# Another order of the second matrix product in the last steps, with a third buffer and two borrowed banks

## The edit

- In step 63 the closing matmuls of tile 58 go ahead of the opening ones of tile 59; before, they came behind. From step 64 on the opening matmuls of a tile go ahead of the closing ones of the tile before it; before, they came behind.
- From step 63 on a tile's rounded rows are turned one step earlier, between those two groups.
- `q_t` has three buffers, and the copy to it waits for the closing matmuls of tile `t-3`.
- The first half of a tile waits for the addition of the first half of the tile that had the bank (`added`), the second half for that of the second (`out_ready`); before, both waited for `out_ready`.
- Tile 61 uses the banks `ht_ps` and `lora_ps`, and so tile 63 follows tile 59 in its banks.

```diff
--- before.py
+++ after.py
@@ -124,7 +124,7 @@
         lifted = sb("lifted", [P, D])
         q = [sb(f"q{u}", [P, D], BF16) for u in range(DEEP)]
         xscale = [sb(f"xscale{u}", [P, 2]) for u in range(DEEP)]
-        q_t = [sb(f"q_t{u}", [P, KC, P], F32R) for u in range(2)]
+        q_t = [sb(f"q_t{u}", [P, KC, P], F32R) for u in range(3)]
         junk = sb("junk", [P, D], BF16)
         junk1 = sb("junk1", [P, D], BF16)
 
@@ -134,6 +134,7 @@
         qt_ps = psum("qt_ps")
 
         ffn_ps = [[psum(f"ffn_ps{u}{s}") for s in range(2)] for u in range(2)]
+        spare_ps = [ht_ps, lora_ps]
         turn_ps = [ffn_ps[c % 2][c // 2] for c in range(KC)]
 
         ids_landed, lorab_landed = sem("ids_landed"), sem("lorab_landed")
@@ -171,6 +172,15 @@
 
         def exists(t):
             return 0 <= t < TILES
+
+        def bank(t, s):
+
+
+            return spare_ps[s] if t == TILES - 3 else ffn_ps[t % 2][s]
+
+        def bank_before(t):
+
+            return None if t == TILES - 3 else t - 4 if t == TILES - 1 else t - 2
 
         def wait(eng, s, value):
 
@@ -345,8 +355,8 @@
                 if exists(t):
                     wait(act, qt_turned, t + 1)
 
-                    wait(act, both_ready[1], t - 1)
-                    act.activation(q_t[t % 2][:].rearrange("p c t -> p (c t)"), qt_ps[:], ACT.Copy).then_inc(qt_ready, 1)
+                    wait(act, both_ready[1], t - 2)
+                    act.activation(q_t[t % 3][:].rearrange("p c t -> p (c t)"), qt_ps[:], ACT.Copy).then_inc(qt_ready, 1)
                 if i == 0:
                     scale_weight(range(1))
                 if i == 1:
@@ -367,7 +377,7 @@
                     for s in range(2):
                         wait(act, first_ready[s], t + 1)
                         wait(act, ratio_ready, t + 1)
-                        act.activation(ffn_ps[t % 2][s][:], ffn_ps[t % 2][s][:], ACT.Copy, scale=ratio[t % DEEP][:, s:s + 1])\
+                        act.activation(bank(t, s)[:], bank(t, s)[:], ACT.Copy, scale=ratio[t % DEEP][:, s:s + 1])\
                            .then_inc(scaled[s], 1)
 
             def centre_weight(chunks):
@@ -407,9 +417,9 @@
                 return last
 
             def second(t, s, b, last):
-                pe.matmul(ffn_ps[t % 2][s][:], q_t[t % 2][:, b, :], wf_hi[:, b, :], start=not last, stop=False,
+                pe.matmul(bank(t, s)[:], q_t[t % 3][:, b, :], wf_hi[:, b, :], start=not last, stop=False,
                           skip_group_check=True)
-                return pe.matmul(ffn_ps[t % 2][s][:], q_t[t % 2][:, b, :], wf_lo[:, b, :], start=False, stop=last,
+                return pe.matmul(bank(t, s)[:], q_t[t % 3][:, b, :], wf_lo[:, b, :], start=False, stop=last,
                                  skip_group_check=True)
 
             def turn_a(pr):
@@ -426,6 +436,16 @@
                         if o == KC - 1:
                             last.then_inc(wf_turned, 1)
 
+            def turn_rounded(t):
+                if exists(t):
+                    wait(pe, q_ready, t + 1)
+
+                    wait(pe, qt_ready, t)
+                    for c in range(KC):
+                        cs = slice(c * P, (c + 1) * P)
+                        last = pe.matmul(qt_ps[:, cs], q[t % DEEP][:, cs], ident_b[:], start=True, stop=True)
+                    last.then_inc(qt_turned, 1)
+
             def first_blocks(t):
                 if exists(t):
 
@@ -433,8 +453,14 @@
                         pe.wait_ge(wf_lo_ready, (t + 1) * KC // 2)
                     wait(pe, qt_ready, t + 1)
 
-                    wait(pe, out_ready, t - 1)
+                    if bank_before(t) is None:
+                        pe.wait_ge(lo_ready, TILES)
+                        pe.wait_ge(h0_ready, TILES)
+                    else:
+                        wait(pe, added, bank_before(t) + 1)
                     second(t, 0, 0, False).then_inc(first_ready[0], 1)
+                    if bank_before(t) is not None:
+                        wait(pe, out_ready, bank_before(t) + 1)
                     second(t, 1, 2, False).then_inc(first_ready[1], 1)
 
             def last_blocks(t):
@@ -469,15 +495,8 @@
                     if i == 0:
                         pe.wait_ge(wa_lo_ready, KC)
                     attention(i, 1)
-                t = i - 2 - LAG
-                if exists(t):
-                    wait(pe, q_ready, t + 1)
-
-                    wait(pe, qt_ready, t)
-                    for c in range(KC):
-                        cs = slice(c * P, (c + 1) * P)
-                        last = pe.matmul(qt_ps[:, cs], q[t % DEEP][:, cs], ident_b[:], start=True, stop=True)
-                    last.then_inc(qt_turned, 1)
+                if i < TILES:
+                    turn_rounded(i - 2 - LAG)
                 t = i + 2
                 if exists(t):
 
@@ -500,11 +519,13 @@
                     turn_second(range(1, 3))
 
 
-                if i < TILES:
-                    first_blocks(i - 2 - LAG)
-                last_blocks(i - 3 - LAG)
-                if i >= TILES:
-                    first_blocks(i - 2 - LAG)
+                if i == TILES - 1:
+                    last_blocks(i - 3 - LAG)
+                first_blocks(i - 2 - LAG)
+                if i >= TILES - 1:
+                    turn_rounded(i - 1 - LAG)
+                if i != TILES - 1:
+                    last_blocks(i - 3 - LAG)
                 if i % 2 == 1 and exists(i + 3) and (i == -3 or i >= 2 + LAG):
                     turn_a((i + 3) // 2)
 
@@ -583,11 +604,11 @@
                 if exists(t):
                     wait(dve, xscale_ready, t + 1)
                     wait(dve, both_ready[0], t + 1)
-                    dve.scalar_tensor_tensor(out=h1[t % H1][:], in0=ffn_ps[t % 2][0][:], scalar=xscale[t % DEEP][:, 0:1],
+                    dve.scalar_tensor_tensor(out=h1[t % H1][:], in0=bank(t, 0)[:], scalar=xscale[t % DEEP][:, 0:1],
                                              in1=h1[t % H1][:], op0=ALU.mult, op1=ALU.add).then_inc(added, 1)
                     wait(dve, both_ready[1], t + 1)
                     wait(dve, added, t + 1)
-                    dve.scalar_tensor_tensor(out=h1[t % H1][:], in0=ffn_ps[t % 2][1][:], scalar=xscale[t % DEEP][:, 1:2],
+                    dve.scalar_tensor_tensor(out=h1[t % H1][:], in0=bank(t, 1)[:], scalar=xscale[t % DEEP][:, 1:2],
                                              in1=h1[t % H1][:], op0=ALU.mult, op1=ALU.add).then_inc(out_ready, 1)
                 if i % 2 == 0 and exists(i + 2):
                     pr = (i + 2) // 2
```

## The program it belongs to

```python
h = embed[x] + (lora_A[x] @ lora_B) * 2
h = h + layernorm(h) @ (W + delta_W).T                    # "attention"
h = h + dequant(quant_fp8(layernorm(h))) @ dequant(quant_fp8(weight)).T
# quant_fp8: blocks of 128 along a row, s = max(abs(block)) / 448, q = fp8_e4m3(block / s); dequant: q * s
```

## Baseline

| | before |
|---|---|
| median of 3 runs | 418.76 us (418.5 to 424.51) |
| the profiled execution: time, span | 417.77 us, 415.8 us |
| PE (TensorE) busy | 388.7 us, 93% |
| DVE (VectorE) busy | 374.0 us, 90% |
| ACT (ScalarE) busy | 332.8 us, 80% |
| POOL (GpSimd) busy | 347.3 us, 84% |
| chain that ended last | PE 86%, DVE 6%, ACT 3%, issue 2% |

### Its profile

One profiled execution on the slowest core, in us unless ns is written; L12 is line 12 of the kernel. 1 busy time (PEld: TensorE's weight loads), 2 busy tenths in 40 slices (PEclk: granted clock), 3 DMA queues, 4 the chain that ended last, 5 costly groups with the idle time before them and its releaser, 6 DMA issues.

```text
span 415.8 us, 7717 instructions
## 1 busy us (share of the span) xinstructions
PE 388.7 (93%) x1984; PEld 303.8 (73%) x1984; DVE 374.0 (90%) x977; ACT 332.8 (80%) x722; POOL 347.3 (84%) x365
## 2 busy tenths in 40 slices
PE   0477999999999999999999999999999999999986
PEld 0356677777787778777777777777877787777853
DVE  4697899999999999999999999999999999999895
ACT  4977888888888888888888888888888888888854
POOL 6467989998998889998999899988999899895670
PEclk9998999999999999999999999999999999999999
DMA  7611123232323232332232223323333323231112
GB/s 235 201 41 40 31 74 96 86 103 79 101 80 103 82 101 79 103 94 88 79 102 88 95 96 85 101 82 102 80 102 83 100 80 103 91 101 45 47 72 107
DMA packets 18435, 38.02 MB, mean 91 GB/s; under 512 B 3416, under 2 KB 4440, under 8 KB 18392
## 3 DMA queue, kind: packets, MB, share of 16 engines
q0 software_dynamic: 7168, 17.31, 17.3%
q1 hardware_dynamic: 11088, 19.96, 12.6%
q10 hardware_dynamic: 136, 0.26, 0.3%
HBM read 20.74 MB, written 16.78 MB: 90 GB/s over the span
## 4 chain that ended last, share of the span: by engine, by line
PE 86%; DVE 6%; ACT 3%; issue 2%; DMA 1%; POOL 1%; SPq 0%; DVEq 0%; POOLq 0%
PE y_ps L405 40%; PE ffn_ps L410 14%; PE ffn_ps L412 14%; PE ht_ps L465 6%; PE lora_ps L488 4%; PE qt_ps L479 3%; PE ht_ps L495 3%; DMA wf_in<-in_L_ffn_weight_dram 1%; ACT wf_v L290 1%; PE lora_ps L419 1%; DVE h L590 1%; DVE h L586 1%; DVE v L621 1%; ACT wa_in L376 1%; DVE bmax L602 1%
## 5 line engine op out<-in xcount | busy, mean ns | idle before, releaser
L410 PE MATMUL ffn_ps<-wf_hi,q_t 128*128 128x512 f32 x256 | 102.2, 399 | 1.9 <-DVE h L590 0.9
L412 PE MATMUL ffn_ps<-wf_lo,q_t 128*128 128x512 f32 x256 | 101.2, 395 | 0.0
L247 POOL DMA_INDIRECT base<-_L_tok_embed_weight_dram,ids x64 | 67.4, 1053 | 19.4 <-issue 19.1
L370 ACT ACTIVATE ffn_ps<-ffn_ps,ratio 128x512 f32<-128x512 f32 x128 | 78.8, 660 | 5.2 <-PE ffn_ps L412 5.2
L272 POOL TENSOR_TENSOR q<-lifted,raster 128x512 bf16<-128x512 f32 x64 | 75.1, 1174 | 5.0
L362 ACT ACTIVATE lo_t<-ht_ps 128x512 fp32r<-128x512 f32 x64 | 38.3, 598 | 51.2 <-PE ht_ps L495 51.2
L268 POOL TENSOR_TENSOR lifted<-v,raster 128x512 f32<-128x512 f32 x64 | 74.5, 1164 | 4.6 <-DVE raster L641 4.5
L240 POOL DMA_INDIRECT a_rows<-in_L_tok_lora_A_dram,ids x64 | 65.8, 1028 | 12.6 <-issue 9.0
L405 PE MATMUL y_ps<-wa_lo,hi_t 128*128 128x512 f32 x256 | 76.1, 419 | 0.0
L405 PE MATMUL y_ps<-wa_hi,hi_t 128*128 128x512 f32 x256 | 71.9, 402 | 3.8 <-DVE h L655 3.7
L405 PE MATMUL y_ps<-wa_hi,lo_t 128*128 128x512 f32 x256 | 69.8, 394 | 0.0
(11 more groups left out here) (72 smaller groups left out, 691.3 us busy)
## 6 DMA issues: line engine op xcount, KB each, us to landing
out<-h SPq DMA_DIRECT2D x64, 256.0 KB, 2.0
wf_in<-in_L_ffn_weight_dram SPq DMA_DIRECT2D x4, 256.0 KB, 5.1
wa_in<-in_L_attn_W_dram SPq DMA_DIRECT2D x4, 256.0 KB, 6.4
wd_in<-in_L_attn_delta_W_dram SPq DMA_DIRECT2D x4, 256.0 KB, 7.3
a_rows<-in_L_tok_lora_A_dram,ids POOLq DMA_INDIRECT x64, 3.0
base<-_L_tok_embed_weight_dram,ids POOLq DMA_INDIRECT x64, 3.8
lora_b<-in_L_tok_lora_B_dram ACTq DMA_DIRECT2D x1, 256.0 KB
ids_raw<-in_x_dram SPq DMA_DIRECT2D x1, 32.0 KB, 1.7
```

The source lines that it names most:

```text
L247: pool.indirect_dma_start(base[t % 4][:], None, embed, bass.IndirectOffsetOnAxis(ap=ids[:, t:t + 1], axis=0))\
L370: act.activation(ffn_ps[t % 2][s][:], ffn_ps[t % 2][s][:], ACT.Copy, scale=ratio[t % DEEP][:, s:s + 1])\
L410: pe.matmul(ffn_ps[t % 2][s][:], q_t[t % 2][:, b, :], wf_hi[:, b, :], start=not last, stop=False, skip_group_check=True)
L412: return pe.matmul(ffn_ps[t % 2][s][:], q_t[t % 2][:, b, :], wf_lo[:, b, :], start=False, stop=last, skip_group_check=True)
```

## Measured

The kernel now needs 0.56% more time.

| | before | after |
|---|---|---|
| median | 418.07 us (18 runs) | 420.51 us (18 runs) |
| ratio to before, 95% interval | | 1.0056 [1.0036, 1.0077] |
| profiled execution: time, span | 417.77, 415.8 us | 418.81, 417.0 us |
| tail: start of tile 63's attention to the end of the last addition | 393.62 to 413.21: 19.59 us | 393.22 to 414.24: 21.02 us |

The kernel became about 2.3 us slower (0.0056 x 418.07), inside the 2% and inside the range. The tail grew by 1.43 us. Ahead of it nothing grew: tile 63's attention starts 0.40 us earlier than before, and already the first matmul came 0.56 us earlier (12.18 against 12.74 us). Some executions of most kernels, the one before too, take about 6 us more, in the two that were profiled ahead of the tail; the ratios leave them out, but for that of the order alone, and those two profiles serve for their tails alone.

What follows compares the result with a forecast made beforehand. TensorE, busy 93%, was taken to bound the body, so only the tail of about 19 us could change. Its delayed openings and closing additions, ending near 414.8 instead of 413.21, were summed to 1.5 us more: 420.2 us, range 418.2 to 421.0.

Steps and rivals of the forecast that it cites:

- 1.5 us more in the last 19 us: Tail behind tile 63's attention: delays and back-to-back additions sum to 1.5 us more, 0.4%.
- delays ScalarE's queue: Step 63: tile 59 opens 0.93 us later, so ScalarE's scaling, centring and copy of tile 60 move by about 0.93 us.
- tile 59's closing matmuls, which had filled the wait for that copy: Tail: they now stand behind tile 60's opening; from there copy, matmuls and scalings loop at about 2.55 us a tile.
- the 0.85 us wait for tile 59's banks: Tail, tile 61's opening: this wait goes, so it starts at about 404.0, 0.1 us earlier.
- tile 62 waits for tile 60's banks: Tail: tile 60's closings and additions come later, delaying tile 62 by 0.3 us for its first bank, near 0.9 its second.
- The two delays: Tile 62's waits for tile 60's banks: another 0.3 us for the first bank, near 0.9 for the second.
- their four additions run back to back: Tail's end: four VectorE additions of 0.75 us, some 0.86 apart, start near 411.45 and end near 414.8; before, 413.21.
- the forecast's own steps: Tail: delays of openings, then additions ending near 414.8 against 413.21 before; the forecast gave the sum as 1.5 us.
- a term that the forecast put at nothing: Outside the tail: TensorE, busy 93%, limits the body; third buffer and finer waits remove no work, so only the tail changes.

## Looking back

### Why the prediction was right, and by how much it fell short

The prediction was 420.2 us with a range of 418.2 to 421.0, from 1.5 us more in the last 19 us; measured were 420.51 us and a ratio of 1.0056 [1.0036, 1.0077], about 2.3 us more. That the two times lie only 0.3 us apart is partly luck: the forecast added its 1.5 us to the 418.76 us known then, a median of three, and the median of 18 runs is 418.07. The fair comparison is 1.5 us forecast against 2.3 measured (1.5 to 3.2 by the interval).

The main cause is the new order of the second product's matmuls. With the old order put back, and the third buffer, the waits by bank and the borrowed banks kept, the stretch from the start of tile 63's attention to the end of the last addition, the tail, took 18.85 us; with the new order it took 21.02, and in the kernel before 19.59. So the order costs 2.17 us, where the buffers and banks are there to soften it, and they alone gain 0.74. Of the 2.17 us, 1.15 lie ahead of tile 63's opening (16.13 us of the tail against 14.98) and 1.02 behind it.

Point by point, in us from the start of tile 63's attention:

| step | before | forecast | after |
|---|---|---|---|
| copy of tile 60's turned block starts | 6.26 | 7.19 | 7.20 |
| tile 60 opens | 6.90 | 7.83 | 7.83 |
| tile 61 opens | 10.53 | 10.4 | 10.41 |
| tile 63 opens | 15.73 | 16.1 | 16.13 |
| first addition of tile 62 | 15.42 | 17.8 | 17.90 |
| last addition ends | 19.59 | 21.2 | 21.02 |

- The forecast said that closing tile 58 ahead of opening tile 59 delays ScalarE's queue, and so tile 60, by 0.93 us. That held: with tile 59 opened ahead of tile 58's closing again, and all else as changed, tile 60 opened at 6.89 us and the tail took 20.12 us, 0.90 less. TensorE had work in either order; what matters is that tile 59's opening releases ScalarE, whose scaling of 59, centring of 63 and copy of 60 stand in one queue.
- It said that tile 59's closing matmuls, which had filled the wait for that copy, now stand behind it. That is so (the wait grew from 0.60 to 2.50 us), and it costs the tail nothing: with them put back ahead of tile 60's opening the wait fell to 1.14 us and the tail stayed at 21.01 us. The chain goes from copy to opening to scaling to the next copy, 2.6 us for each tile, and TensorE has time left in it.
- It said that the 0.85 us wait for tile 59's banks vanishes, and that tile 62 waits for tile 60's banks instead. It did: tile 62 waited 0.55 us for tile 60's first addition, its two halves opened 0.77 us apart (tile 61's 0.57), and tile 63 opened 0.40 us later than before. The two delays were forecast at 0.3 us and near 0.9; reckoned from the 2.58 us between the openings of tiles 60 and 61 they were 0.37 and 0.57. The new order alone, without the borrowed banks, the finer waits and the third buffer, made three such waits of 1.4 us and a tail of 24.03 us.
- It said that the closings of tiles 62 and 63 come together and their four additions run back to back. They did. Before, tile 62 closed ahead of tile 63's opening, so that its additions were done before tile 63's were due. This is the largest step of the 1.43 us: from tile 63's opening to the end it took 3.86 us before and 4.89 after. Both kernels with the old order have 3.86 or 3.87 there, with the buffers or without, and all with the new one 4.86 to 4.90; no run put back the last step's order alone. The forecast had the four additions 0.86 us apart; they started 0.86, 0.66 and 0.85 apart, and so the end came at 21.02 us and not at 21.2. (From the forecast's own steps the sum is 1.6 us, 414.8 less 413.21, and not 1.5.)

The Trainium skill, in PSUM — Partial Sum Buffer, section "Engine vs sequencer instructions", says that ScalarE's and VectorE's queues are strict FIFO and that matmuls start and complete in program order. The trace agrees: tile 59's bank was scaled at 399.13 us, but its closing matmuls began at 402.30, behind those of tile 60, which waited for their copy until 401.05.

What fell short is the size: the sum stopped at the tail, forecast at 1.5 us and 1.43 in the profile, and about 0.9 us of the measured 2.3 lies outside it, a term that the forecast put at nothing. With ten unread matmuls of 0.23 us in TensorE's 2.5 us wait, the tail of the profile stayed at 21.00 us and the ratio was 1.0030 [1.0017, 1.0043]. This speaks for a cost of the wait beyond its length, which comes in some executions and not in others: the spans spread over 4.7 us with the wait, over 1.3 us with it filled, and over 2.4 us in the kernel before. With the wait, the four executions at a mean granted clock of 0.996 have spans of 416.7 to 417.0 us and the eleven at 0.986 to 0.992 have 417.7 to 421.4, so the longer ones go with a lower clock; the profile from which 1.43 us was read is one of the four. It is not settled, since the intervals overlap, and the way of it stays open: no profile caught a stretch below full clock inside the tail, and with the closing of tile 59 put back ahead of the opening of tile 60, which leaves two waits of about 1.15 us, the ratio was no lower, 1.0062 [1.0032, 1.0093].

### What to carry to other kernels

In a pipeline that empties, look for the engine whose queue feeds all the others (here ScalarE's scaling and copying) and issue first what releases it; moving matmuls into TensorE's idle time beside it bought 0.01 us of tail here. Between two groups of matmuls of equal length no rule says which goes first; ask which engine stands still until it is done. In step 63 the opening released ScalarE, and putting the closing ahead of it cost 0.90 us; at the end the closing let VectorE's additions start, and with the new order, which puts the opening ahead of it, the stretch behind tile 63's opening took 1.02 us more. A change that brings buffers and an order together is worth timing in its parts: here the buffers gained 0.74 us of tail, and the order cost 2.17 with them and 4.44 without.

### What the runs showed of the hardware

After a wait TensorE's first matmul of 128x512 takes 0.31 to 0.34 us to the next one, where matmuls in a row start 0.23 us apart, and this at a granted clock of 1.00 (401.05 to 401.39 and 406.58 to 406.89 after the change). It isn't the wait alone: the first one behind the turning matmuls took 0.31 us too, with no wait listed (402.30 to 402.61). Also unexpected was the spread of the executions with TensorE's wait of 2.5 us, spans of 416.7 to 421.4 us, against 417.0 to 418.3 with unread matmuls in it and 415.2 to 417.6 in the kernel before.
